# Reordering the tail of a state-space block and its expert layer, and fetching part of the next group's work into it

## The chip, the cores and the metric

The kernel runs on one core of a Trainium2 chip. The metric is the time of one execution on the device, in microseconds. The engines are called PE (TensorE, matrix multiplies), DVE (VectorE), ACT (ScalarE), POOL (GpSimd) and SP (the queue that issues transfers); they run side by side, each through its own list of instructions in order, and meet only at semaphores.

## The reference, cut to what matters

Four sequences of 512 tokens, width 128, pass through one layer: attention, experts, a state-space block, experts again. Each of the four adds to x, on a norm of x. The part that the change touches is this:

```python
def _L0_ffn_ref(x, gate_w, expert_w):
    scores = jnp.einsum('bsh,eh->bse', x, gate_w)
    onehot = jax.nn.one_hot(jnp.argmax(scores, axis=-1), 8, dtype=x.dtype)
    expert_out = jnp.einsum('bsh,efh->bsef', x, expert_w)      # all 8 experts
    return x + jnp.einsum('bsef,bse->bsf', expert_out, onehot)
...
# end of the state-space block
    y = _ssd(x * dt[..., None], A * dt, Bh, Ch).reshape(b, l, 256)
    y = y * _silu(z)
    y = (y - mean(y)) * rsqrt(var(y) + 1e-5) * norm_w + norm_b
    return y @ W_out
...
x = x + _L0_attn_a_ref(_layernorm(x), ...)
x = x + _L0_ffn_ref(_layernorm(x), gate_w, expert_w)           # layer f = 0
x = x + _L0_attn_b_ref(_layernorm(x), ...)
x = x + _L0_ffn_ref(_layernorm(x), gate_w, expert_w)           # layer f = 1
```

## The kernel before, in words

Attention for all four sequences comes first (some 342 us) and is not touched. The rest, the function `mix`, works on G = 2 groups of GB = 2 sequences (halves b = 0, 1). A sequence has NT = 4 tiles of 128 tokens, a group GT = 8 tiles. For each group g, in order: first norm (on `x_all`, by ACT, `first_apply`), first expert layer (f = 0), norm, state-space block, norm, second expert layer (f = 1), store. Each engine's order is written out by hand, and the waits are on semaphore counts; nothing is scheduled by a planner.

*An expert layer.* PE turns the normed tiles (`turn(k, b)`: four transposes into bank b; k = 0 is the group's first norm, 1 the norm before the state-space block, 2 the norm after it), ACT copies them to `xnT` (`turned_copy`), PE makes the gate scores (`gate_scores`), DVE the one-hot of the best expert (`argmax`, five small instructions). `experts(f, b)` computes 8 units per half: a unit u is one tile times four experts (128x512) into one of EX_BANKS = 6 banks in turn, so a unit waits until the unit six before it has been read. Units 0 to 3 of a half are experts 0 to 3 of its four tiles, 4 to 7 the other experts. OFF = 2 tiles of each half have their first four experts weighed by ACT (`weigh`, four instructions a tile into `weighed`), summed by POOL and added to `res` by POOL (`add_weighed`); POOL has added the normed x to `res` before that (`base`). DVE adds all the rest: `add_experts` walks three turns of eight instructions, (experts 0 to 3, tiles 0, 1), (4 to 7, tiles 0, 1), (4 to 7, tiles 2, 3), the two tiles taken alternately. The third turn waits for POOL (`off_ok`), as both write the same tiles of `res`.

*The tail of the state-space block.* A loop over the 8 tiles (n, "chunks") runs on all engines: PE `within(n)`, `turn_within(n - 1)`, `from_state(n - 1)`, `state_terms(n + 1)`, `log_decay(n + 2)`; DVE `states(n)`, `mixed(n + 1)`, `output(n - 1)`, `y_stats(n - 2)`; POOL gates y with z (`gated`). Then each half's y is normed (`y_spread` on DVE, `y_deviation` on ACT, `y_apply` on DVE), turned in pairs of tiles (`y_turn` on PE, `y_turned_copy` on ACT), multiplied by the output weights (`y_out` on PE), added to `res` (`add_out` on DVE), and normed for the experts (`norm_stats`, `deviation`, `norm_apply`).

*Towards the next group.* DVE takes the statistics of the next group's x in chunks 0 and 1 (`first_stats`), ACT the deviation, DVE the scale (`first_scale`), and ACT applies the norm after its last weighing. All this is done in the last group too, on a group that does not exist. PE transposes the next group's tiles after all experts and waits for `pass_ok`, a memset that DVE issues after its last add, before the next group's experts. POOL's `base(0, b)` of the next group writes `res`, so it waits until the stored output of the old group has left (`out_ok`).

Of the kernel before, what the change touches and what calls it, by code (L numbers as in the profile page):

```python
# [16 lines left out]
ALU = mybir.AluOpType  # L17
ACT = mybir.ActivationFunctionType
AX = mybir.AxisListType

P = 128
NB, N, D = 4, 512, 128
NT = N // P
# [774 lines left out]
def mix(nc, sem, psum, bank, cst, ident, eps, ones, o_all, x_all, w, w_ok, cum_parts, out):  # L798
# [26 lines left out]
    with ExitStack() as mem:  # L825
# [113 lines left out]
        with nc.Block() as block:  # L939
# [32 lines left out]
            def _(pool):  # L972
# [10 lines left out]
                for g in range(G):  # L983
# [12 lines left out]
                    def add_weighed(f, b):  # L996
                        q = (g * FFNS + f) * GB + b
                        half = E // 4
                        pool.wait_ge(wgh_ok, (q + 1) * OFF * E // 2)
                        nc.gpsimd.tensor_tensor(weighed[:, :, 0:half, :], weighed[:, :, 0:half, :], weighed[:, :, half:2 * half, :], ALU.add).then_inc(sum_ok, 1)  # L1000
                        pool.wait_ge(sum_ok, 2 * q + 1)
                        nc.gpsimd.tensor_tensor(weighed[:, :, 0, :], weighed[:, :, 0, :], weighed[:, :, 1, :], ALU.add).then_inc(sum_ok, 1)
                        pool.wait_ge(base_ok, q + 1)
                        pool.wait_ge(sum_ok, 2 * q + 2)
                        tiles = slice((b + 1) * NT - OFF, (b + 1) * NT)
                        nc.gpsimd.tensor_tensor(res[:, tiles, :], res[:, tiles, :], weighed[:, :, 0, :], ALU.add).then_inc(off_ok, 1)

# [51 lines left out]
            def _(dve):  # L1059
# [44 lines left out]
                for g in range(G):  # L1104
# [42 lines left out]
                    def add_experts(f, b, turns=(0, 1, 2)):  # L1147
                        q = (g * FFNS + f) * GB + b
                        dve.wait_ge(arg_ok, q * 5 + 5)
                        dve.wait_ge(base_ok, q + 1)  # L1150
                        for turn in turns:
                            k, tiles = TURNS[turn]
                            for e in range(E // 2):
                                for i, t in enumerate(tiles):
                                    n, u = b * NT + t, (b * 2 + k) * NT + t
                                    if e == 0:
                                        dve.wait_ge(ex_ok, (g * FFNS + f) * GT * 2 + u + 1)
                                        if t >= NT - OFF:
                                            dve.wait_ge(off_ok, q + 1)
                                    if e or k and t < NT - OFF:  # L1160
                                        dve.wait_ge(acc_ok, q * TERMS_B + turn * E + 2 * e + i - 1)
                                    nc.vector.scalar_tensor_tensor(  # L1162
                                        out=res[:, n, :], in0=bank[2 + u % EX_BANKS][:, e * D:(e + 1) * D],
                                        scalar=onehot[:, n, k * E // 2 + e:k * E // 2 + e + 1], in1=res[:, n, :],
                                        op0=ALU.mult, op1=ALU.add).then_inc(acc_ok, 1)
# [168 lines left out]
                    def add_out(b):  # L1334
                        dve.wait_ge(ba_ok, g * GB + b + 1)
                        dve.wait_ge(yw_ok, g * GB + b + 1)
                        nc.vector.tensor_tensor(res[:, b * NT:(b + 1) * NT, :], res[:, b * NT:(b + 1) * NT, :],
                                                bank[b].rearrange("p (t d) -> p t d", t=NT), ALU.add).then_inc(ywa_ok, 1)
                        dve.wait_ge(ywa_ok, g * GB + b + 1)
# [9 lines left out]
                    for n in range(GT):  # L1349
                        states(n)  # L1350
                        if n + 1 < GT:
                            mixed(n + 1)
                        if n >= 1:
                            output(n - 1)
                        if n >= 2:
                            y_stats(n - 2)

                        if n < GB:
                            dve.wait_ge(pja_ok, NB)
                            first_stats((g + 1) * GB + n, n, other)  # L1360

                        if n == GT - 2:
                            y_spread(0)
                        if n == GT - 1:
                            y_apply(0)
                    output(GT - 1)
                    y_stats(GT - 2)
                    add_out(0)
                    norm_stats(2, 0)
                    y_stats(GT - 1)  # L1370
                    y_spread(1)
                    norm_apply(2, 0)
                    y_apply(1)
                    argmax(1, 0)
                    add_out(1)
                    norm_stats(2, 1)
                    norm_apply(2, 1)
                    add_experts(1, 0)
                    argmax(1, 1)
                    for b in range(GB):  # L1380
                        first_scale((g + 1) * GB + b, b)
                    add_experts(1, 1)
                    dve.wait_ge(acc_ok, (g + 1) * FFNS * GB * TERMS_B)
                    nc.vector.memset(spare[:, 2 * GB:], 0.0).then_inc(pass_ok, 1)

            @block.scalar
            def _(act):
# [23 lines left out]
                for g in range(G):  # L1411
# [19 lines left out]

                    for b in range(GB):
                        turned_copy(0, b)
# [120 lines left out]
                    for p in range(GT // 4):  # L1554
                        y_turned_copy(p)
                    deviation(2, 0)
                    y_deviation(1)
                    for b in range(GB):
                        first_deviation((g + 1) * GB + b, b)
                    turned_copy(2, 0)  # L1560
                    for p in range(GT // 4, GT // 2):
                        y_turned_copy(p)
                    deviation(2, 1)
                    weigh(1, 0)
                    turned_copy(2, 1)
                    weigh(1, 1)
                    for b in range(GB):
                        first_apply((g + 1) * GB + b, b, GT - g * GT)

            @block.tensor  # L1570
            def _(pe):
# [25 lines left out]
                for g in range(G):  # L1597
                    def turn(k, b):
                        if k == 0:
                            pe.wait_ge(x0_ok, (g * GB + b + 1) * NT)  # L1600
                        else:
                            pe.wait_ge(xs_ok if k == 1 else xn_ok, (g * GB + b + 1) * NT)
# [12 lines left out]

                    def experts(f, b):
                        q0 = (g * FFNS + f) * GB
                        for n, k, u in expert_units(b):
                            if u >= EX_BANKS:
# [7 lines left out]

                    turn(0, 0)
                    gate_scores(0, 0)
                    turn(0, 1)  # L1630
                    pe.wait_ge(pass_ok, g + 1)
                    experts(0, 0)
# [190 lines left out]
                    pe.wait_ge(xd_ok, g * GT // 2 + GT // 2)  # L1823
                    pe.wait_ge(gm_ok, g * GB + GB)
                    for n in range(GT):
                        within(n)
# [5 lines left out]
                        if n + 2 < GT:  # L1832
                            log_decay(n + 2)
                    turn_within(GT - 1)
                    from_state(GT - 1)
                    def y_turn(b):
                        for p in range(b * NT // 2, (b + 1) * NT // 2):
                            pe.wait_ge(yn_ok, g * GT + 2 * p + 2)
                            for n in (2 * p, 2 * p + 1):
                                for k in range(2):  # L1840
                                    last = nc.tensor.transpose(bank[2 + p][:, (n % 2 * 2 + k) * P:(n % 2 * 2 + k + 1) * P], y[:, n, k * P:(k + 1) * P], ident)  # L1841
                            last.then_inc(yt_ok, 1)

                    def y_out(b):
                        for t in range(NT):
                            n = b * NT + t
                            pe.wait_ge(ytc_ok, g * GT // 2 + n // 2 + 1)
                            dst = bank[b][:, t * D:(t + 1) * D]
                            for k in range(2):
# [3 lines left out]

                    y_turn(0)
                    y_out(0)
                    turn(2, 0)
                    y_turn(1)
                    gate_scores(1, 0)
                    y_out(1)
                    experts(1, 0)  # L1860
                    turn(2, 1)
                    gate_scores(1, 1)
                    experts(1, 1)

# [35 lines left out]
```

## Time and profile before

| | us |
|---|---|
| median of 3 runs | 619.23 (619.23 to 621.39) |
| profiled execution, its time | 623.46 |
| profiled execution, span from first to last instruction | 621.7 |
| PE busy in it | 525.4 |
| DVE busy in it | 444.8 |
| ACT busy in it | 348.6 |
| POOL busy in it | 194.2 |

Durations and times of day below are of the profiled execution and count from the start of its span. Busy time is an average over stages that have different limits, so the rows are taken from the stages that the change touches. A row of a timeline gives the start, the duration of a run of like instructions, the engine, the line, the operation with output and inputs, the shape and the count; in brackets stands how long the engine was idle before it and what ended that.

### The profile page before, as it was taken

What the parts mean: (1) busy time and instruction counts of PE and PEld (TensorE: products, weight loads), DVE (VectorE), ACT (ScalarE), POOL (GpSimd) and SP (SyncE); (2) the same over time, 40 slices, a digit from 0 to 9 for tenths busy, and PEclk for the clock granted to TensorE, in tenths of its full rate; (3) what the DMA queues carried; (4) which work ended last, traced back from release to release, by engine and by line L of the source; (5) the groups of instructions that cost most, each with busy time, mean ns of one, the idle gap of its engine ahead of it and who ended that gap; (6) DMA issues with size and microseconds to landing.
All of it is one profiled execution on the core that took longest, in us unless ns stands there. A gap on an engine that the chain in (4) does not pass through costs nothing. (4 is left out here: it accounts for less than half of the span.)

```text
span 621.7 us, 20787 instructions
## 1 busy us (share of the span) xinstructions
PE 525.4 (85%) x7916; PEld 346.4 (56%) x7916; DVE 444.8 (72%) x1659; ACT 348.6 (56%) x755; POOL 194.2 (31%) x169
## 2 busy tenths in 40 slices
PE   3506999999999999999997696889959979789695
PEld 2304666666666666666664554555655436456462
DVE  6712767777677777777776468879867798789766
ACT  3602666666667666666665526676622546677323
POOL 4005513233332122333300513027812530068322
PEclk9956999999999999999999788989988998999969
DMA  6787543334444433344400810010000000100001
GB/s 162 221 236 178 150 111 93 82 98 123 123 119 114 111 93 98 88 117 123 121 6 3 229 26 0 9 30 4 3 0 18 17 1 2 28 13 4 1 2 34
DMA packets 40062, 46.49 MB, mean 75 GB/s; under 512 B 7057, under 2 KB 31313, under 8 KB 40017
## 3 DMA queue, kind: packets, MB, share of 16 engines
q1 hardware_dynamic: 39252, 44.61, 27.9%
q10 hardware_dynamic: 765, 1.28, 0.7%
q8 instruction: 29, 0.48, 0.3%
q14 instruction: 16, 0.13, 0.1%
HBM read 38.66 MB, written 7.21 MB: 74 GB/s over the span
## 5 line engine op out<-in xcount | busy, mean ns | idle before, releaser
L717 PE MATMUL psum<-rel,qd 128*32 128x256 f32 (+9 forms) x2048 | 126.2, 348 | 22.7 <-DMA ks<-k_parts 22.7
L554 POOL TENSOR_TENSOR qd<-qr,cst 128x512 f32<-128x512 f32 (+1 forms) x32 | 76.2, 2383 | 169.8 <-DMA qr<-q_late 149.7
L757 PE MATMUL psum<-cst,pr 128*128 128x128 f32 x640 | 98.3, 284 | 0.4 <-ACT pr L662 0.4
L671 ACT ACTIVATE pt<-psum 128x128 f32<-128x128 f32 (+3 forms) x128 | 55.7, 435 | 70.0 <-PE psum L757 66.9
L757 PEld LDWEIGHTS psum<-cst,pr 128*128 128x128 f32 x640 | 67.7, 140 | 27.9 <-issue 24.1
L620 DVE COPY pt<-psum 128x128 f32<-128x128 f32 (+3 forms) x128 | 62.4, 487 | 19.6 <-PE psum L757 18.7
L717 PEld LDWEIGHTS psum<-rel,qd 128*32 128x32 f32 x2048 | 45.6, 111 | 52.4 <-issue 41.3
L614 DVE TENSOR_REDUCE negm<-psum 128x1 f32<-128x32 f32 (+9 forms) x160 | 52.6, 340 | 27.0 <-PE psum L736 17.9
L730 PE MATMUL psum<-ks,qs 96*32 96x32 bf16 (+15 forms) x1024 | 68.8, 283 | 0.5 <-issue 0.5
L662 ACT ACTIVATE pr<-pr,negm 128x352 f32<-128x352 f32 (+2 forms) x96 | 59.0, 646 | 8.3 <-DVE negm L602 8.3
L1625 PE MATMUL psum<-ex_sb,c_xnT 128*128 128x512 f32 x128 | 60.1, 621 | 2.8 <-DVE res L1162 2.5
L665 ACT ACTIVATE pr<-psum,negm 128x32 f32<-128x32 f32 (+9 forms) x160 | 56.2, 404 | 7.7 <-DVE negm L614 6.9
L1162 DVE SCALAR_TENSOR_TENSOR res<-psum,onehot,res 128x128 f32<-128x128 f32 x192 | 51.8, 343 | 11.1 <-PE psum L1625 6.0
L771 PE MATMUL psum<-pt,vh 128*32 128x128 f32 x1280 | 48.0, 276 | 5.3 <-ACT pt L671 5.3
L602 DVE CUSTOM_DVE_ANT_0 pr<-psum,rr,negl 128x288 f32<-128x288 f32 x96 | 47.9, 512 | 2.1
L1028 POOL TENSOR_TENSOR lm<-lm,gm 128x1024 f32<-128x1024 f32 x16 | 37.7, 2358 | 19.3 <-ACT lm L1511 14.2
L1625 PEld LDWEIGHTS psum<-ex_sb,c_xnT 128*128 128x128 f32 x128 | 24.9, 202 | 32.4 <-issue 23.1
L678 ACT ACTIVATE rr<-psum 128x512 f32<-128x512 f32 x48 | 28.7, 597 | 22.6 <-PE psum L717 22.6
L730 PEld LDWEIGHTS psum<-ks,qs 96*32 96x32 bf16 x1024 | 30.8, 99 | 17.1 <-issue 1.2
L771 PEld LDWEIGHTS psum<-pt,vh 128*32 128x32 f32 x1280 | 32.2, 109 | 13.3 <-DVE pt L620 12.9
L1429 ACT ACTIVATE weighed<-psum,onehot 128x128 f32<-128x128 f32 x64 | 17.4, 383 | 28.1 <-PE psum L1625 15.5
L736 PE MATMUL psum<-mneg,msel 128*32 128x32 bf16 x640 | 32.1, 181 | 0.0
(192 smaller groups left out, 886.3 us busy)
## 6 DMA issues: line engine op xcount, KB each, us to landing
qr<-q_late SPq DMA_DIRECT2D x15, 768.0 KB, 6.8
rel<-in_relx SPq DMA_DIRECT2D x16, 272.0 KB, 6.4
qr<-q_late SPq DMA_DIRECT2D x15, 256.0 KB, 4.1
q_parts<-qpt SPq DMA_DIRECT2D x4, 768.0 KB, 6.1
cum_l<-in_head_sel SPq DMA_DIRECT2D x8, 384.0 KB, 7.9
qs<-q_parts SPq DMA_DIRECT2D x15, 192.0 KB
qs<-q_parts SPq DMA_DIRECT2D x15, 128.0 KB
k_parts<-kpt SPq DMA_DIRECT2D x12, 128.0 KB, 5.3
```

The lines of the kernel that those rows point to most:

```text
L554: nc.gpsimd.tensor_tensor(qd[i][:, blocks, :].rearrange("p k (b a) -> p b k a", a=QB), qr[i][:, :, :].rearrange("p b (k a) -> p b k a", a= ...
L614: nc.vector.tensor_reduce(negm[:, m % STEPS:m % STEPS + 1], s_bank[m % S_BANKS][:, 0:(n + 1) * TQ], AX.X, ALU.max, negate=True).then_inc(m ...
L620: nc.vector.tensor_copy(pt[t][:, :, r, :], t_bank[m % T_BANKS][:, 0:(t + 1) * P].rearrange("p (j m) -> p j m", m=P)).then_inc(ev[0], 1)
L662: nc.scalar.activation(pr[n][:, 0:(n + 1) * TQ], pr[n][:, 0:(n + 1) * TQ], ACT.Exp, bias=negm[:, m % STEPS:m % STEPS + 1], scale=-1.0).the ...
L665: nc.scalar.activation(pr[n][:, 0:(n + 1) * TQ], s_bank[m % S_BANKS][:, 0:(n + 1) * TQ], ACT.Exp, bias=negm[:, m % STEPS:m % STEPS + 1]).t ...
L671: nc.scalar.activation(pt[t][:, :, r, :], t_bank[m % T_BANKS][:, 0:(t + 1) * P].rearrange("p (j m) -> p j m", m=P), ACT.Copy).then_inc(ev[ ...
L717: last = nc.tensor.matmul(to[row:row + 32, 0:hi - lo], qd[i][:, first // QB, 32 * c:32 * c + 32], rel[i][:, N - first + lo:N - first + hi] ...
L730: last = nc.tensor.matmul(s[row:row + 32, 0:w], qs[i][:, c, 2 * first:2 * first + 2 * QB], ks[i][:, c, 0:w], start=n >= WIDE, stop=n >= WI ...
L757: last = nc.tensor.transpose(t_bank[m % T_BANKS][:, j * P:(j + 1) * P], pr[n][:, j * P:(j + 1) * P], ident)
L771: last = nc.tensor.matmul(o_bank[VW * b:VW * b + VW, t * P:(t + 1) * P], vh[i][:, b * NT + j, :], keys[:, :, place(b), :], start=(j == 0), ...
L1162: nc.vector.scalar_tensor_tensor(out=res[:, n, :], in0=bank[2 + u % EX_BANKS][:, e * D:(e + 1) * D], scalar=onehot[:, n, k * E // 2 + e:k ...
L1625: nc.tensor.matmul(bank[2 + u % EX_BANKS], tile(n), w.ex[:, 4 * k:4 * k + 4, :].rearrange("p e d -> p (e d)"), start=True, stop=True).then ...
```

## The change

PE, DVE and ACT get another order at the end of the state-space loop: y's first half is normed ahead of the last outputs and turned ahead of the last chunk's turn; y's second half is normed ahead of the residual norm of the first half; the pairs are turned and projected pair by pair, with the first half's turn for the experts between the last two pairs; the second half's turn stands inside the first half's experts. On POOL, `add_weighed` handles one tile at a time and `off_ok` counts tiles. If there is a next group, its first norm is applied and its first half transposed and copied inside the last experts, and PE's first experts of the next group wait for the banks instead of for `pass_ok`. If there is none, the first statistics, deviations, scales and the norm are left out, as is the memset.

```diff
 def add_weighed(f, b):
     q = (g * FFNS + f) * GB + b
     half = E // 4
-    pool.wait_ge(wgh_ok, (q + 1) * OFF * E // 2)
-    nc.gpsimd.tensor_tensor(weighed[:, :, 0:half, :], weighed[:, :, 0:half, :], weighed[:, :, half:2 * half, :], ALU.add).then_inc(sum_ok, 1)
-    pool.wait_ge(sum_ok, 2 * q + 1)
-    nc.gpsimd.tensor_tensor(weighed[:, :, 0, :], weighed[:, :, 0, :], weighed[:, :, 1, :], ALU.add).then_inc(sum_ok, 1)
     pool.wait_ge(base_ok, q + 1)
-    pool.wait_ge(sum_ok, 2 * q + 2)
-    tiles = slice((b + 1) * NT - OFF, (b + 1) * NT)
-    nc.gpsimd.tensor_tensor(res[:, tiles, :], res[:, tiles, :], weighed[:, :, 0, :], ALU.add).then_inc(off_ok, 1)
+    for j in range(OFF):
+        at = q * OFF + j
+        n = (b + 1) * NT - OFF + j
+        pool.wait_ge(wgh_ok, (at + 1) * E // 2)
+        nc.gpsimd.tensor_tensor(weighed[:, j, 0:half, :], weighed[:, j, 0:half, :], weighed[:, j, half:2 * half, :], ALU.add).then_inc(sum_ok, 1)
+        pool.wait_ge(sum_ok, 2 * at + 1)
+        nc.gpsimd.tensor_tensor(weighed[:, j, 0, :], weighed[:, j, 0, :], weighed[:, j, 1, :], ALU.add).then_inc(sum_ok, 1)
+        pool.wait_ge(sum_ok, 2 * at + 2)
+        nc.gpsimd.tensor_tensor(res[:, n, :], res[:, n, :], weighed[:, j, 0, :], ALU.add).then_inc(off_ok, 1)
@@ DVE, add_experts
                         if t >= NT - OFF:
-                            dve.wait_ge(off_ok, q + 1)
+                            dve.wait_ge(off_ok, q * OFF + t - (NT - OFF) + 1)
@@ DVE, add_out
-    dve.wait_ge(yw_ok, g * GB + b + 1)
+    dve.wait_ge(yw_ok, g * GT // 2 + (b + 1) * NT // 2)
@@ DVE, the loop over chunks and what follows
     for n in range(GT):
         states(n)
+        if n == GT - 1:
+            y_apply(0)
         if n + 1 < GT:
             mixed(n + 1)
...
-        if n < GB:
+        if n < GB and g + 1 < G:
             dve.wait_ge(pja_ok, NB)
             first_stats((g + 1) * GB + n, n, other)
         if n == GT - 2:
             y_spread(0)
-        if n == GT - 1:
-            y_apply(0)
     output(GT - 1)
     y_stats(GT - 2)
+    y_stats(GT - 1)
+    y_spread(1)
     add_out(0)
     norm_stats(2, 0)
-    y_stats(GT - 1)
-    y_spread(1)
+    y_apply(1)
     norm_apply(2, 0)
-    y_apply(1)
-    argmax(1, 0)
+    if g + 1 < G:
+        for b in range(GB):
+            first_scale((g + 1) * GB + b, b)
     add_out(1)
     norm_stats(2, 1)
+    argmax(1, 0)
     norm_apply(2, 1)
     add_experts(1, 0)
     argmax(1, 1)
-    for b in range(GB):
-        first_scale((g + 1) * GB + b, b)
     add_experts(1, 1)
-    dve.wait_ge(acc_ok, (g + 1) * FFNS * GB * TERMS_B)
-    nc.vector.memset(spare[:, 2 * GB:], 0.0).then_inc(pass_ok, 1)
@@ ACT
-    for b in range(GB):
+    for b in range(1 if g else 0, GB):
         turned_copy(0, b)
...
     for p in range(GT // 4):
         y_turned_copy(p)
+    y_deviation(1)
+    if g + 1 < G:
+        for b in range(GB):
+            first_deviation((g + 1) * GB + b, b)
     deviation(2, 0)
-    y_deviation(1)
-    for b in range(GB):
-        first_deviation((g + 1) * GB + b, b)
-    turned_copy(2, 0)
     for p in range(GT // 4, GT // 2):
         y_turned_copy(p)
+    turned_copy(2, 0)
     deviation(2, 1)
     weigh(1, 0)
     turned_copy(2, 1)
+    if g + 1 < G:
+        for b in range(GB):
+            act.wait_ge(base_ok, (g * FFNS + 1) * GB + b + 1)
+            first_apply((g + 1) * GB + b, b, GT)
+        act.wait_ge(t_ok, (g + 1) * TURNED * GB + 1)
+        nc.scalar.activation(xnT[:, 0, :], bank[0], ACT.Copy).then_inc(tc_ok, 1)
     weigh(1, 1)
-    for b in range(GB):
-        first_apply((g + 1) * GB + b, b, GT - g * GT)
@@ PE, turn and experts
         if k == 0:
             pe.wait_ge(x0_ok, (g * GB + b + 1) * NT)
+            if g:
+                pe.wait_ge(arg_ok, ((g * FFNS - 1) * GB + b) * 5 + 2)
...
-    def experts(f, b):
+    def experts(f, b, lo=0, hi=2 * NT):
         q0 = (g * FFNS + f) * GB
-        for n, k, u in expert_units(b):
+        for n, k, u in list(expert_units(b))[lo:hi]:
+            if u < EX_BANKS and g and f == 0:
+                held = 4 * NT - EX_BANKS + (u - 4 * NT) % EX_BANKS
+                by_vector, count = unit_read(held)
+                if by_vector:
+                    pe.wait_ge(acc_ok, (q0 - GB) * TERMS_B + count)
+                else:
+                    pe.wait_ge(wgh_ok, (q0 - GB) * OFF * E // 2 + count)
...
-    turn(0, 0)
+    if g == 0:
+        turn(0, 0)
     gate_scores(0, 0)
     turn(0, 1)
-    pe.wait_ge(pass_ok, g + 1)
+    if g == 0:
+        pe.wait_ge(pass_ok, 1)
@@ PE, the end of the state-space block (y_turn(p) and y_out(p) now handle one pair of tiles)
+    for p in range(GT // 4):
+        y_turn(p)
     turn_within(GT - 1)
     from_state(GT - 1)
...
-    y_turn(0)
     y_out(0)
+    y_out(1)
+    y_turn(2)
+    y_turn(3)
+    y_out(2)
     turn(2, 0)
-    y_turn(1)
+    y_out(3)
     gate_scores(1, 0)
-    y_out(1)
-    experts(1, 0)
+    experts(1, 0, 0, 6)
     turn(2, 1)
+    experts(1, 0, 6)
     gate_scores(1, 1)
-    experts(1, 1)
+    experts(1, 1, 0, 3)
+    if g + 1 < G:
+        turn(0, 0, g + 1)
+    experts(1, 1, 3)
```

## Rows read from the trace of the kernel before

**Rows 1.** The page, part 4: shares of the chain by engine

```profile
PE 21%; DVE 10%; ACT 6%; POOL 2%; SPq 2%; issue 2%; DMA 2%; POOLq 0%; DVEq 0%; ACTq 0%
```

**Rows 2.** Timeline of PE, one chunk and the tail of group 0

```profile
429.57 1.10 PE L1762 MATMUL psum<-c_turned,bt 128*128 128x256 f32 x4 [0.65 <-DVE st L1304]
...
450.54 0.60 PE L1799 MATMUL psum<-st,xbc 128*64 128x256 f32 x4
452.24 1.30 PE L1841 MATMUL psum<-cst,y 128*128 128x128 f32 x8 [1.10 <-DVE y L1331]
453.58 2.05 PE L1851 MATMUL psum<-wo_n,c_turned 128*128 128x128 f32 x16
459.75 0.79 PE L1604 MATMUL psum<-cst,c_xn 128*128 128x128 f32 x4 [4.12 <-DVE c_xn L1120]
461.57 1.97 PE L1841 MATMUL psum<-cst,y 128*128 128x128 f32 x8 [1.03 <-DVE y L1331]
463.33 1.72 PE L1613 MATMUL psum<-gate_sb,c_xnT 128*128 128x8 f32 x8
464.90 3.76 PE L1851 MATMUL psum<-wo_n,c_turned 128*128 128x128 f32 x16
468.45 8.00 PE L1625 MATMUL psum<-ex_sb,c_xnT 128*128 128x512 f32 x16
...
489.03 7.13 PE L1625 MATMUL psum<-ex_sb,c_xnT 128*128 128x512 f32 x16 [0.33 <-DVE c_spare L1384]
```

**Rows 3.** Windows: stretch, length, busy time (count) of each engine, PEclk, DMA share, GB/s

```profile
462.00:466.00 4.00, 4.00 (x21) 4.00 (x20) 0.94 (x6) 1.19 (x2) 0.00 (x0) 0.50 0.00 0
...
470.00:474.00 4.00, 4.00 (x10) 1.83 (x9) 3.56 (x19) 2.04 (x8) 1.28 (x1) 0.95 0.00 0
```

**Rows 4.** Timeline of DVE, tail of group 0 and first layer of group 1

```profile
451.29 1.54 DVE L1331 TENSOR_SCALAR y<-y,c_mv,c_rs 128x256 f32<-128x256 f32 x4
...
459.82 2.35 DVE L1331 TENSOR_SCALAR y<-y,c_mv,c_rs 128x256 f32<-128x256 f32 x4
...
468.76 0.69 DVE L1337 TENSOR_TENSOR res<-res,psum 128x512 f32<-128x512 f32 x1 [2.60 <-PE psum L1851]
...
471.14 0.18 DVE L1117 RECIPROCAL c_rs<-c_sd 128x4 f32<-128x4 f32 x1 [0.36 <-ACT c_sd L1415]
...
472.39 4.28 DVE L1162 SCALAR_TENSOR_TENSOR res<-psum,onehot,res 128x128 f32<-128x128 f32 x16
...
479.62 0.18 DVE L1137 TENSOR_REDUCE top<-psum 128x4 f32<-128x32 f32 x1
...
486.70 2.16 DVE L1162 SCALAR_TENSOR_TENSOR res<-psum,onehot,res 128x128 f32<-128x128 f32 x8 [0.88 <-POOL res L1006]
...
497.25 2.16 DVE L1162 SCALAR_TENSOR_TENSOR res<-psum,onehot,res 128x128 f32<-128x128 f32 x8 [0.87 <-POOL res L1006]
```

**Rows 5.** Timeline of POOL, the same stretch

```profile
459.77 1.27 POOL L994 TENSOR_TENSOR res<-res,c_xn 128x512 f32<-128x512 f32 x1 [5.28 <-DVE c_xn L1120]
...
491.19 1.27 POOL L991 TENSOR_TENSOR res<-x_all,c_xn 128x512 f32<-128x512 f32 x1 [3.38 <-DMA out<-res]
```

**Rows 6.** The instructions of line 1331: durations in ns, least/median/most

```profile
L1331 DVE TENSOR_SCALAR y<-y,c_mv,c_rs x16: 400/404/1376, 451.3 to 592.0; 128x256 f32<-128x256 f32 x16
```

**Rows 7.** Groups by line and shape, POOL: busy us, mean ns | idle before

```profile
L1000 POOL TENSOR_TENSOR weighed<-weighed 128x512 f32<-128x512 f32 x8 | 10.1, 1268 | 34.4 <-ACT weighed L1429 34.4
...
L1002 POOL TENSOR_TENSOR weighed<-weighed 128x256 f32<-128x256 f32 x8 | 5.8, 727 | 0.6
```

**Rows 8.** Timeline of ACT, end of group 0

```profile
483.42 3.20 ACT L1403 ACTIVATE c_xn<-x_all,first_offset,first_rs 128x128 f32<-128x128 f32 x8
```

**Rows 9.** The chain in order of time, group 1: start, us, what

```profile
556.63 0.78 DVE first_stats L1070 x4
557.54 0.28 DVE first_mv L1074 x3
```

**Rows 10.** The instructions of line 1625, as in rows 6

```profile
L1625 PE MATMUL psum<-ex_sb,c_xnT x128: 592/592/1061, 359.0 to 615.1; 128*128 128x512 f32 x128
```

More of the change, by code:

```diff
@@ L1597, in _, with turn @@
                 for g in range(G):
-                    def turn(k, b):
+                    def turn(k, b, g=g):
                         if k == 0:
                             pe.wait_ge(x0_ok, (g * GB + b + 1) * NT)
+                            if g:
+                                pe.wait_ge(arg_ok, ((g * FFNS - 1) * GB + b) * 5 + 2)
                         else:
@@ L1824, in _, with y_turn @@
                     pe.wait_ge(gm_ok, g * GB + GB)
+                    def y_turn(p):
+                        pe.wait_ge(yn_ok, g * GT + 2 * p + 2)
+                        for n in (2 * p, 2 * p + 1):
+                            for k in range(2):
+                                last = nc.tensor.transpose(bank[2 + p][:, (n % 2 * 2 + k) * P:(n % 2 * 2 + k + 1) * P], y[:, n, k * P:(k + 1) * P], ident)
+                        last.then_inc(yt_ok, 1)
                     for n in range(GT):
@@ L1833, in _, with y_out @@
                             log_decay(n + 2)
+                    for p in range(GT // 4):
+                        y_turn(p)
                     turn_within(GT - 1)
                     from_state(GT - 1)
[L1836 to L1848, printed above, removed]
+                    def y_out(p):
+                        b = 2 * p // NT
+                        pe.wait_ge(ytc_ok, g * GT // 2 + p + 1)
+                        for n in (2 * p, 2 * p + 1):
+                            dst = bank[b][:, n % NT * D:(n % NT + 1) * D]
                             for k in range(2):
```

## The prediction

> **What bounds the kernel now.** I read the page's chain first: it is spread thinly over the engines, PE leading [rows 1], so no engine is the bound and each stretch has to be taken by itself. The change touches the two tails, where a group's state-space output turns into its second expert layer, the layer's POOL sums, and the head of the next group. So I read each engine's timeline of group 0's tail; group 1's shows the same work later. It is a relay: PE projects, DVE norms, PE does the experts, ACT and POOL sum, DVE adds, each waiting for the one before. PE [rows 2] has a 4.12 us hole before the norm's transposes and then runs everything slowly: 16 projection matmuls take 2.05 us at 453.58 and 3.76 us at 464.90. The granted clock says why [rows 3]: 0.50 from 462 to 466, the 1.2 GHz level, and nearly full again from 470 on. DVE [rows 4] is idle 2.60 us before the second `add_out`, and stops 0.87 or 0.88 us for POOL in an `add_experts`. That is the slack: the tail's experts start at 468.45 on PE and 472.39 on DVE, because the second half's y is normed only after the first half's whole residual norm, and the next group's first norm waits until all is over.
>
> **The change part by part** (in group 0's own clock; all new times are estimates from the rows).
>
> *Front of the tail.* `y_apply(0)` now comes before `output(6)`: 1.54 us at about 448.6 instead of 451.29 [rows 4]. PE turns the two pairs (together 1.30 us at 452.24 now) before the last chunk's `turn_within` and `from_state`, which end at 452.2 instead of 451.14, and projects both pairs at once, 2.05 us, to 454.25 [rows 2]. `output(7)` starts at 452.25; it stood behind `y_apply(0)` until 452.8. Then 0.9 for its two instructions, 0.1 and 0.73 for POOL's gate (the price of a 256-wide product [rows 7]) and 0.8 for `y_stats(7)` and `y_spread(1)`: DVE reaches `add_out(0)` at 454.9, the projection being ready. Add and statistics are 2.0 (468.76 to 471.14 less a wait of 0.36): 456.9. `y_apply(1)` now goes first. It lasted 2.35 us at 459.82 against 1.54 for its twin; POOL's `base(1,0)` ran beside it, from 459.77 [rows 5], which in the new order comes later, so I take 1.54 and its reciprocal: tiles 4 and 5 are ready at 458.0, all at 458.7, and `norm_apply(2,0)` (1.25) ends at 460.0, about as before.
>
> One normalising instruction took 1376 ns against a median of 404 [rows 6]. The Trainium skill (SBUF — State Buffer, Who interferes with whom) says that such a DVE instruction and a GpSimd one share a port pair, and the second to start blocks until the first is done; the trace agrees here. By that rule the gain is the 10.4 us below; were the long instruction due to something else and stayed, each tail would be 0.8 longer and the gain 8.8. The rule also speaks against the new place of `first_scale`, beside `base(1,0)`; I cost that at nothing because DVE waits for PE's last projection there anyway, and at up to 1.2 us without that cover.
>
> *PE up to the experts.* PE is idle from 454.25 to 458.0, 3.75 us against 4.12 now, so I take the low clock again, with its prices in [rows 2]: 0.88 for each pair's transposes (1.76 from 461.57 to 463.33), 1.78 for each half of a projection (3.55 from 464.90 to 468.45), 0.88 for `turn(2,0)`, 1.57 for the scores (463.33 to 464.90). Two pairs, projection, turn, projection, scores: the experts start at 465.75, 2.7 us earlier, and the last projection ends at 464.4, where DVE had to wait until 468.76. At the high clock this would take about 2.5 us less (2.05 against 3.76 for the same 16 matmuls).
>
> *DVE up to the experts.* From the second `add_out` to the adds it is 468.76 to 472.39 now, 3.63 us. New: plus `argmax(1,0)`, five instructions of 0.2, 1.1 in all [rows 4], which used to run in a hole, less the 0.36 us wait for the deviation that it hides: 4.4. So `add_experts(1,0)` starts at 468.8: **3.6 us gained**.
>
> *GpSimd tile by tile.* Three instructions of 1.27, 0.73 and 0.72 become six. The 512- and 256-wide forms differ by 0.54 us [rows 7], so a 128-wide one should cost 0.46 (0.73 less half of 0.54): a tile is 0.73 + 0.46 + 0.46 and 0.2 between, 1.86; two are 3.7 against 2.94. The bounds for 128 wide are half of 0.73 and the whole. The first tile can start while ACT still weighs the second. DVE takes the tiles alternately, so it needs the second tile one instruction (0.27) after the first. In the tail's first half `base(1,1)` (1.27) stands ahead in POOL's queue, until 470.15; the tiles are done at 472.05 and 473.95, DVE wants the second at 473.4 and ends at 475.9 instead of 479.6: the stall stays near 0.6 instead of 0.87. In group 0's first layer POOL's queue is free: **0.4 gained**. If 128 wide cost 0.73, each of the five layers in which POOL is last would lose 1.05, 5 us in all.
>
> *Second half.* PE goes on from 465.75 with 16 units of 0.89 (7.13 us for eight at 489.03 [rows 2]), 0.3 for the rest of the low clock, two turns of 0.6 and the scores. Units 12 and 13 are there at 479.65 and 480.55, DVE having ended its first turn at 479.15, so PE is last there. In group 0 ACT's `first_apply` (3.20 us for eight [rows 8]) goes into ACT's hole from 472.7, but the copy of the next group's transpose stands ahead of `weigh(1,1)`; the transpose follows unit 10, at 477.25, so weighing starts at 478.5 instead of 477.45. POOL's second tile is done at 483.35 and DVE at 485.3 against 488.86: still **3.6** at the end of group 0. In group 1 nothing of this stands in the way, and four `first_scale` instructions are out: 484.3 in group 0's clock, **4.4 gained**.
>
> *Into group 1.* Now PE's experts begin at 489.03 behind a memset of DVE [rows 2], and the layer ends 10.55 us after the last add of the old group (497.25 + 2.16 against 486.70 + 2.16 [rows 4]). In the new order the transposes, scores and first units are done or under way. What is late next is POOL's `base(0,1)`: it waits for the output's DMA, 2.3 us behind the last add (its own start is 491.19 now [rows 5]), until 487.65, and with 1.27 and two tiles POOL is done at 492.7. DVE ends at 494.65, 9.35 behind the last add: **1.2 more**. Group 1's chain starts from there, so all of it shifts.
>
> *Left-overs of the last group.* The statistics of a group that doesn't exist stand in DVE's chain once, at 556.63, 0.78 and 0.28 [rows 9]; PE has a wait of 0.65 behind their like in group 0 at 429.57 [rows 2]. Between 0.65 and 1.06 I take **0.8**. The last `first_apply` and the memset lie beside the end: nothing.
>
> **Sum.** 3.6 + 1.2 + 0.8 + 4.4 + 0.4 = 10.4 us off the profiled execution's 623.46 (span 621.7 and 1.76 around it): 613.1. The median of the runs shown is 619.23, 0.993 of the profiled one; by that ratio 608.9.
>
> **Rivals.**
> *PE keeps the high clock* through both tails: the hole is shorter than now, and the work behind it unbroken. Then the last projection ends near 462 and DVE begins the experts 2.45 us sooner, twice: 15.3 off, 604.0. Against it: this kind of hole brought the low clock in both tails. A low stretch that ends sooner lies between.
> *POOL is last in every layer*: 128-wide instructions at 0.73 us, 5 us given back, 613.9. Against it stands the step between the widths [rows 7].
> *The work moves but not the end*: the tail is bound by DVE's own queue, where 16 adds take 4.28 us and 8 take 2.16, and none of that goes away. Against it: DVE's holes of 2.60 and 0.88 alone make 3.5 [rows 4]. It would give 618 to 620.
> *The other side: the low clock lasts through the experts.* Two turns now stand inside the expert layer; their waits for xn and for the first norm could hold up PE so that the clock stays at 1.2 GHz until the tail ends. An expert matmul has 1061 ns at low against 592 at high [rows 10], 0.47 more, and 64 stand in the two tails. It decides from 22 of them on (10.4 / 0.47) beyond those slow today; all would cost 30 and give 638, half 624. Against it: I find no wait over 1 us in front of either turn, and today the clock rose while PE did this same work.
>
> **How the numbers follow.** As forecast, low clock in front of the experts: 0.55. High clock: 0.20. POOL: 0.14. No move: 0.06. Slower: 0.05. 0.5%, 3.1 us, is about what a measurement of this kernel can tell from no change: faster 0.89, same 0.06, slower 0.05. The lower end is the high-clock case with 128-wide sums at half of 0.73, of which PE then lets 2 us through: 602. The upper end is the POOL case with a y normalisation that stays long (1.6): 615.5. That leaves out the last two cases and the corners of the others.
>
> **What would show it.** `add_experts(1,0)` begins 17.2 us after the last `from_state` begins, instead of 21.9; a 128-wide sum lasts 0.46, both `y_apply` 1.54; PE's first expert matmul of group 1 comes 5 us sooner; POOL's `base(0,1)` and its sums are what DVE waits for in group 1's first layer; group 1 has no first statistics. Wrong would be: a low clock beyond 470, stalls of DVE for POOL over 1.5 us in each layer, or PE waiting for `x0_ok` before the moved turn.

## The result, and the profile after

The changed kernel takes 605.16 us (median of 4 runs, 601.84 to 607.22) against 619.62 before: a ratio of 0.974, interval 0.969 to 0.979. A second measurement gave 605.42 and 0.974 (0.971 to 0.977). Forecast was 608.9, within 602.0 to 615.5, so the direction and the range held; the forecast gain was 1.7%, the measured one 2.6%. What has to be explained is the 0.9% by which the forecast fell short.

The profiled execution has a span of 603.1 us against 621.7. To see where the 18.6 us lie, cut both traces at the same instructions:

| stage | before | after | difference | forecast |
|---|---|---|---|---|
| start of the span to attention's last transposes | 340.57 | 337.64 | -2.9 | 0 |
| to the second `argmax` of group 0 | 29.72 | 29.58 | -0.1 | -0.4 |
| to the seventh `from_state` of group 0 | 79.02 | 78.30 | -0.7 | 0 |
| tail of group 0: to its last add | 39.55 | 32.83 | -6.7 | -3.6 |
| boundary: to the end of group 1's first half layer | 10.55 | 9.11 | -1.4 | -1.2 |
| to the seventh `from_state` of group 1 | 80.15 | 79.80 | -0.4 | -0.8 |
| tail of group 1: to its last add | 39.43 | 33.18 | -6.3 | -4.4 |

The first row is no work of the change: attention is the same code, and that stage ended between 337.15 and 339.90 in the profiled executions below. Nor is the third row: a low stretch of PE's clock at 412.4 to 415.8 of the old trace is missing in the new one, and a second profile of the changed kernel had 79.83 us there. The tails hold nearly all of the gain and nearly all of the miss.

PE's timeline of group 0's tail answers to [rows 2]. Its columns are start, duration, engine, line, operation, output and inputs, shape, count, and the idle time ahead with its cause.

```profile
447.60 0.60 PE L1816 MATMUL psum<-st,xbc 128*64 128x256 f32 x4
448.13 2.05 PE L1870 MATMUL psum<-wo_n,c_turned 128*128 128x128 f32 x16
453.66 1.61 PE L1846 MATMUL psum<-cst,y 128*128 128x128 f32 x8 [3.48 <-DVE y L1333]
455.06 2.01 PE L1870 MATMUL psum<-wo_n,c_turned 128*128 128x128 f32 x8
...
457.73 1.15 PE L1870 MATMUL psum<-wo_n,c_turned 128*128 128x128 f32 x8
...
459.53 5.40 PE L1640 MATMUL psum<-ex_sb,c_xnT 128*128 128x512 f32 x12
...
470.39 0.60 PE L1612 MATMUL psum<-cst,c_xn 128*128 128x128 f32 x4
470.83 4.46 PE L1640 MATMUL psum<-ex_sb,c_xnT 128*128 128x512 f32 x10
...
476.40 7.16 PE L1640 MATMUL psum<-ex_sb,c_xnT 128*128 128x512 f32 x16
```

The hole is 3.48 us (forecast 3.75). Behind it the same half projection takes 2.01 us at 455.06 and 1.15 at 457.73, so the clock rose between them. In the old tail PE was slow from the hole until 470; here the experts run fast from their first instruction. Group 1's first experts start 30.9 us behind the seventh `from_state` instead of 39.7.

The windows (stretch, its length, busy time and count of PE, PE's weight loads, DVE, ACT and POOL, then the granted clock) answer to [rows 3]: group 0's tail first, then group 1's.

```profile
454.00:458.00 4.00, 4.00 (x21) 3.64 (x20) 3.03 (x10) 1.23 (x3) 1.27 (x1) 0.57 0.00 0
458.00:462.00 4.00, 4.00 (x22) 2.76 (x22) 2.80 (x16) 0.86 (x2) 0.00 (x0) 1.00 0.03 6
...
574.00:578.00 4.00, 2.60 (x11) 2.37 (x12) 3.11 (x16) 1.49 (x3) 0.69 (x1) 0.50 0.01 4
578.00:582.00 4.00, 4.00 (x26) 4.00 (x25) 0.49 (x1) 0.60 (x1) 0.57 (x1) 0.65 0.00 0
```

The low level, 1.2 GHz, lasts 3.4 us in group 0 and 6.8 in group 1, against 10.2 in each tail before.

DVE's timeline of group 0's tail and of group 1's first half layer answers to [rows 4].

```profile
444.75 1.44 DVE L1333 TENSOR_SCALAR y<-y,c_mv,c_rs 128x256 f32<-128x256 f32 x4
...
452.87 1.38 DVE L1333 TENSOR_SCALAR y<-y,c_mv,c_rs 128x256 f32<-128x256 f32 x4
...
455.61 1.25 DVE L1083 SCALAR_TENSOR_TENSOR first_offset<-first_mv,first_rs 128x4 f32<-128x4 f32 x1
...
458.98 0.69 DVE L1339 TENSOR_TENSOR res<-res,psum 128x512 f32<-128x512 f32 x1 [1.85 <-PE psum L1870]
...
463.13 4.47 DVE L1164 SCALAR_TENSOR_TENSOR res<-psum,onehot,res 128x128 f32<-128x128 f32 x17
468.16 1.90 DVE L1164 SCALAR_TENSOR_TENSOR res<-psum,onehot,res 128x128 f32<-128x128 f32 x7 [0.56 <-POOL res L1008]
...
476.45 1.90 DVE L1164 SCALAR_TENSOR_TENSOR res<-psum,onehot,res 128x128 f32<-128x128 f32 x7 [0.68 <-POOL res L1008]
...
485.55 1.91 DVE L1164 SCALAR_TENSOR_TENSOR res<-psum,onehot,res 128x128 f32<-128x128 f32 x7 [1.39 <-POOL res L1008]
```

`y_apply(1)` is down from 2.35 to 1.38 us. The instruction that had been long, the first of the four, ended at 461.19 in the old trace, 0.15 us behind POOL's `base(1,0)`; now the first of `y_apply(0)` ends 0.15 us behind POOL's gate of y, and its row is 1.44 long. `first_scale`, four columns wide, now takes 1.25 us beside POOL's `base(1,0)`; it is covered, because DVE waits another 1.85 for PE. The third turn takes one instruction (the 17th) and then waits for POOL's second tile, as worked out.

POOL's timeline of the same stretch answers to [rows 5]; the third row, `base(0,1)`, waits for the output's transfer.

```profile
455.56 1.27 POOL L994 TENSOR_TENSOR res<-res,c_xn 128x512 f32<-128x512 f32 x1 [5.57 <-DVE c_xn L1122]
...
467.07 0.46 POOL L1006 TENSOR_TENSOR weighed<-weighed 128x128 f32<-128x128 f32 x1
...
480.69 1.27 POOL L991 TENSOR_TENSOR res<-x_all,c_xn 128x512 f32<-128x512 f32 x1 [3.11 <-DMA out<-res]
```

The left-overs of the last group show in PE's pitch from group 1's third to its fourth chunk. Timeline of PE before, then after:

```profile
556.94 1.10 PE L1779 MATMUL psum<-lm,xb 128*32 128x64 f32 x64
...
562.10 1.10 PE L1779 MATMUL psum<-lm,xb 128*32 128x64 f32 x64
```

```profile
545.79 1.10 PE L1796 MATMUL psum<-lm,xb 128*32 128x64 f32 x64
...
549.79 1.10 PE L1796 MATMUL psum<-lm,xb 128*32 128x64 f32 x64
```

5.16 us became 4.00, 1.16 less (forecast 0.8). In group 0, which keeps its statistics, the same pitch stayed: 4.88 and 4.89. The whole stage shows less of it, as low-clock stretches lie elsewhere in it than before.

### The profile page after: what moved, and what is told of

Its sections match the earlier page's. It is cut to its first block and busy times, and to the rows that moved or that the text cites. A ratio compares the mean times of both kernels' runs of the same rounds, so it can differ in the third digit from the quotient of the medians.

```text
span 603.1 us, 20781 instructions
## 1 busy us (share of the span) xinstructions
PE 519.4 (86%) x7916; PEld 342.0 (57%) x7916; DVE 440.9 (73%) x1635; ACT 345.0 (57%) x745; POOL 198.0 (33%) x193
## 5 line engine op out<-in xcount | busy, mean ns | idle before, releaser
L1640 PEld LDWEIGHTS psum<-ex_sb,c_xnT 128*128 128x128 f32 x128 | 24.0, 197 | 30.5 <-issue 20.7
```

What stands on the lines that cost most here:

```text
L1640: nc.tensor.matmul(bank[2 + u % EX_BANKS], tile(n), w.ex[:, 4 * k:4 * k + 4, :].rearrange("p e d -> p (e d)"), start=True, stop=True).then ...
```

## The experiments

All are edits of the changed kernel; the diffs are shortened, some of their lines joined, and the comments in them added. "Tails" are the fourth and last stages of the table, 32.83 and 33.18 us in the changed kernel; times of single points count from the seventh `from_state` of their group.

**The tail's order undone** (PE, DVE and ACT as before the change, the rest kept):

```diff
-    y_out(0); y_out(1); y_turn(2); y_turn(3); y_out(2); turn(2, 0); y_out(3)
-    gate_scores(1, 0); experts(1, 0, 0, 6); turn(2, 1); experts(1, 0, 6)
+    y_out(0); y_out(1); turn(2, 0); y_turn(2); y_turn(3); gate_scores(1, 0)
+    y_out(2); y_out(3); experts(1, 0); turn(2, 1)
```

> The changed kernel with the old order at the end of the state-space loop on PE, DVE and ACT (first half of y normed after the last outputs but one, second half after the residual norm, both pairs of a half turned and projected together, the second half's turn behind the first half's experts). The rest of the change stays. My theory: the order carries nearly all of the gain in the tails, so both tails return to 38 to 39.5 us, PE's low clock lasts about 10 us in each again, and the kernel is 10 to 13 us slower than the changed one. Rival (the other edits carry the tails): tails of 35 us or less, under 5 us slower than the changed kernel.

Measured: 618.48 us, 0.995 (0.993 to 0.997) of the kernel before; tails 39.96 and 38.80, boundary 9.12. Timeline of DVE and windows of this kernel:

```profile
458.31 2.35 DVE L1333 TENSOR_SCALAR y<-y,c_mv,c_rs 128x256 f32<-128x256 f32 x4
...
467.25 0.69 DVE L1339 TENSOR_TENSOR res<-res,psum 128x512 f32<-128x512 f32 x1 [2.60 <-PE psum L1870]
```

```profile
458.00:462.00 4.00, 2.60 (x14) 2.36 (x14) 3.11 (x10) 1.19 (x2) 1.27 (x1) 0.62 0.01 2
462.00:466.00 4.00, 4.00 (x21) 4.00 (x20) 0.95 (x5) 0.60 (x1) 0.00 (x0) 0.50 0.00 0
466.00:470.00 4.00, 4.00 (x11) 2.33 (x10) 2.27 (x12) 0.30 (x1) 0.00 (x0) 0.60 0.02 4
```

The long `y_apply(1)`, the 2.60 us wait and the long low clock are all back. The order carries the gain of the tails; the 0.5% that is left of the whole gain is the rest of the change. No run has the old order at the high clock, so how much of the 7.1 and 5.6 us between the tails of the two orders is the longer low stretch (10.2 us in each tail here) stays open.

**First half of y back in its place** (`y_apply(0)` behind `output(6)`, its pairs turned behind the last `from_state`):

```diff
-        if n == GT - 1: y_apply(0)          # ahead of output(6)
+        if n == GT - 1: y_apply(0)          # behind y_stats(5)
```

> The changed kernel with the first half of y back in its old place only: normed after output(6), its pairs turned behind the last chunk's from_state. The rest of the new order stays. My theory: the first add_out moves back from 5.27 to 6.43 us behind the seventh from_state, and since everything behind it in the tail hangs on it, both tails grow by 1.0 to 1.4 us (34 to 34.5 us); 2 to 3 us slower than the changed kernel in all. Rival: the move was hidden, tails within 0.4 us of 32.83 and 33.18.

Measured: 606.87 us, 0.976 (0.973 to 0.980); tails 32.70 and 33.74. By these numbers the rival was right in group 0. But the trace shows why: the first `add_out` came at 6.43, as I expected, and PE's hole, now 3.00 us, brought no low clock in group 0.

```profile
457.28 1.30 PE L1846 MATMUL psum<-cst,y 128*128 128x128 f32 x8 [3.00 <-DVE y L1333]
458.63 1.16 PE L1870 MATMUL psum<-wo_n,c_turned 128*128 128x128 f32 x8
```

Beside the kernel with fillers below, which has no low clock in its tails either (31.51), the edit costs 1.2 in group 0. In group 1 the low stretch was 3.4 us; beside the kernel with the late first norm below, whose tail of group 1 runs the changed kernel's code with a low stretch of 3.4 too (32.64), it costs 1.1. So the move is worth about what I said, and in group 0 the clock gave as much back. The total cannot tell it from the changed kernel.

**Second half of y back behind the residual norm:**

```diff
-    y_apply(1)
     norm_apply(2, 0)
+    y_apply(1)
```

with `turn(2, 0)` ahead of the last two pairs on PE, and its copy on ACT.

> The changed kernel with the second half of y back behind the residual norm of the first half only: y_apply(1) after norm_apply(2,0) on DVE, the first half's turn ahead of the last two pairs on PE, its copy ahead of theirs on ACT. My theory: this is the larger part of the order: y_apply(1) stands beside POOL's base(1,0) again and lasts 2.3 instead of 1.4 us, the last projection ends 3 to 4 us later, and both tails grow by 2.5 to 4 us (35.5 to 37); 5 to 8 us slower than the changed kernel. Rival (the pairwise projection and the first half carry it): tails under 34 us.

Measured: 611.06 us, 0.982 (0.977 to 0.987); tails 34.78 and 35.43, longer by 1.95 and 2.25, below the 2.5 to 4 expected, but the largest of the single moves. Group 1's low stretch was 6.8 us, as in the changed kernel; group 0's was 6.8 against 3.4, so part of its 1.95 may be the clock. The row is 2.34 again, beside POOL's base; timelines of DVE and POOL:

```profile
458.42 2.34 DVE L1333 TENSOR_SCALAR y<-y,c_mv,c_rs 128x256 f32<-128x256 f32 x4
...
464.79 0.69 DVE L1339 TENSOR_TENSOR res<-res,psum 128x512 f32<-128x512 f32 x1 [3.46 <-PE psum L1870]
```

```profile
458.38 1.27 POOL L994 TENSOR_TENSOR res<-res,c_xn 128x512 f32<-128x512 f32 x1 [4.55 <-DVE c_xn L1122]
```

**The second half's turn behind the first half's experts:**

```diff
-    experts(1, 0, 0, 6); turn(2, 1); experts(1, 0, 6)
+    experts(1, 0); turn(2, 1)
```

> The changed kernel with the second half's turn behind all experts of the first half again. My theory: the second half's scores are ready 2 us before DVE asks for them, so this costs 0 to 0.5 us a tail, nothing that the measurement can tell. Rival: PE is what the second half of the tail hangs on, 1 to 1.9 us in each tail.

Measured: 606.91 us, 0.977 (0.973 to 0.980); tails 34.15 and 33.58. My expectation fell: the edit costs 1.3 in group 0, and 0.9 in group 1 beside a tail with the same low stretch (3.4 us: 32.64, see the late first norm below), so the rival was right or nearly so. DVE now stops for PE in the second half.

```profile
475.07 0.35 DVE L1164 SCALAR_TENSOR_TENSOR res<-psum,onehot,res 128x128 f32<-128x128 f32 x1 [0.84 <-PE psum L1640]
475.92 2.16 DVE L1164 SCALAR_TENSOR_TENSOR res<-psum,onehot,res 128x128 f32<-128x128 f32 x8 [0.51 <-PE psum L1640]
```

The scores were ready in time; what was late are the units behind them. PE is only just ahead of DVE in that half, which matters below.

Beside tails with low stretches of like length, the three single moves cost 1.2 and 1.1 us, at most 1.95 and 2.25, and 1.3 and 0.9 in groups 0 and 1. Together that is at most some 4.5 and 4.3 of the 7.1 and 5.6 of the whole order. The rest was not taken apart; the longer low stretch and the projection pair by pair are in it.

**POOL's sums whole again** (three instructions for both tiles, `off_ok` one count):

```diff
-    for j in range(OFF): # 0.73 + 0.46 + 0.46 a tile
+    # both tiles: 1.27 + 0.73 + 0.72
```

> The changed kernel with POOL's sums whole again, as before the change (three instructions for both tiles). The tail below is the time from the start of the seventh from_state of a group to the last add of its second expert layer: 39.55 and 39.43 us before the change, 32.83 and 33.18 with it; the boundary is from there to the end of the next group's first half layer: 10.55 and 9.10. My theory: the sums tile by tile are nearly a wash. In each layer whole sums end 0.7 us earlier after the last weighing, but DVE's third turn needs the first tile too; by the changed kernel's rows group 0's first half layer loses 0.4, the second half of each tail 0.6, the others about 0: 1.0 to 1.8 us slower than the changed kernel. Rival (the sums carry the gain that I under-estimated): 4 to 6 us slower, with stalls of DVE for POOL of 2 us or more in each tail.

Measured: 606.23 us, 0.971 (0.965 to 0.977): no difference from the changed kernel. Tails 33.10 and 33.74, longer by 0.3 and 0.6; boundary 8.78, shorter by 0.3. In the second half of each tail alone, from its `argmax` to the last add, whole sums cost 0.76 and 0.64, as expected; the first halves and the boundary give some of it back. A wash in the total, even more so than expected; nothing of the miss lies here.

**The next group's first norm back behind the experts** (ACT's norm and copy go with it):

```diff
-    experts(1, 1, 0, 3); turn(0, 0, g + 1); experts(1, 1, 3)
+    experts(1, 1)                           # turn(0, 0) at the next group's head
```

> The changed kernel with the next group's first norm, transposes and copy back behind the last experts (ACT applies the norm after its last weighing, PE turns the first half at the head of the next group); the waits on banks instead of the memset stay. My theory: what bounds the first layer of group 1 is POOL's base(0,1), which waits for the transfer of the output, and the units that wait for DVE; so the early norm is worth 0 to 0.7 us only, and the boundary goes from 9.10 to at most 9.8. Rival (the work put inside the experts is what shortens the boundary): the boundary returns to 10.5 or more, 1.4 to 3 us slower than the changed kernel. The tail of group 0 should be 0 to 0.5 us shorter, as nothing stands ahead of the last weighing.

Measured: 605.34 us, 0.973 (0.966 to 0.980), tail of group 0 32.08, boundary 11.64. The total shows nothing, the stage does: the rival was right there. PE waits for the copy at the head, and the low clock of 478 to 482 follows; timeline of PE:

```profile
477.74 1.25 PE L1619 MATMUL psum<-gate_sb,c_xnT 128*128 128x8 f32 x8 [1.35 <-ACT c_xnT L1420]
...
479.73 8.10 PE L1638 MATMUL psum<-ex_sb,c_xnT 128*128 128x512 f32 x16
```

So the early norm is worth 2.5 us at the boundary and costs 0.75 in group 0's tail, where it stands ahead of the last weighing.

**PE kept busy in the tail's hole:**

```diff
     y_out(1)
+    for _ in range(24):
+        nc.tensor.transpose(bank[DEC_BANK][:, 0:P], ident, ident)
     y_turn(2)
```

> The changed kernel with 24 transposes of the identity into an unused bank in PE's hole before the second half of y is turned (about 3.1 us of work in a hole of 3.5), so that PE does not idle there; the results are not read. My theory: the low clock (3.7 us in group 0's tail, 6.6 in group 1's) goes away in both tails, and since PE's second projection is what DVE waits for, 1 to 2 us come out of group 0's tail and 2 to 3 of group 1's: tails of about 31 us, 3 to 5 us faster than the changed kernel. Rival (DVE's own queue bounds the tail by now): granted clock 1.00 throughout, but tails within 0.7 us of 32.83 and 33.18. Second rival: the clock falls all the same, later, inside the experts, and the tails get longer.

Measured: 602.86 us, 0.966 (0.960 to 0.972); tails 31.51 and 31.04. The granted clock is 1.00 throughout both, and DVE's wait before the second `add_out` is 0.45 instead of 1.85; windows of both tails and DVE's row:

```profile
454.00:458.00 4.00, 3.10 (x24) 2.40 (x23) 3.85 (x20) 1.48 (x5) 0.00 (x0) 1.00 0.00 0
...
576.00:580.00 4.00, 3.91 (x31) 3.45 (x32) 1.85 (x8) 1.79 (x3) 1.27 (x1) 1.00 0.00 0
```

```profile
460.39 0.69 DVE L1339 TENSOR_TENSOR res<-res,psum 128x512 f32<-128x512 f32 x1 [0.45 <-PE psum L1870]
```

The low clock that was left, 3.4 and 6.8 us of it, cost 1.3 us in group 0's tail and 2.1 in group 1's.

**PE kept busy in other holes too.** 14 more such transposes ahead of `turn(1, 1)` and of `log_decay(0)` in each group, run twice:

> The changed kernel with the 24 filler transposes in the tail and 14 more (about 1.8 us) in two other holes of PE in each group: ahead of the second half's turn before the state-space block (hole 2.07 us) and ahead of the first log_decay (2.17 us). My theory: the low clock that follows these holes (about 7 and 3.5 us in each group at most) goes, and as PE is on the chain in these stretches, 1 to 2 us come out of each group's middle: 2 to 4 us faster than the fillers of the tail alone. Rival: DVE and the transfers carry these stretches, less than 1 us; or the fillers are in the way of the work behind them, slower.

> The kernel with fillers in the tail and in two holes of each group's middle, timed on the same chip as the changed kernel. My theory (PE's low clock is what the remaining difference was): 4 to 6 us faster than the changed kernel (tails 31.5 and 31.0, middles 2 us shorter each, less what the changed kernel loses only in some executions). Rival (the difference between chips and executions made it): within 2 us of the changed kernel.

Measured: 599.50 us, 0.965 (0.958 to 0.972), and 599.95, 0.965 (0.962 to 0.969), the second time beside the changed kernel itself:

> The changed kernel, unaltered, timed again beside the kernels with fillers. Expected: the ratio to the kernel before of the first measurement, 0.974, within 0.005; tails near 32.8 and 33.2 us with one low stretch each, if the low clock falls alike.

which took 605.42, 0.974 (0.971 to 0.977), with tails of 32.77 and 33.15. So the fillers gain 5.5 us on it. The stages between the layers (rows 3 and 6 of the table) went to 78.2 and 77.0 in the first run and 78.7 and 77.2 in the second, from 80.2 and 79.0 with fillers in the tail alone; but without fillers there they lay between 78.3 and 80.5, and between 77.1 and 79.8, in the profiles of this case. Yet the two sets of fillers have the same ratio to the kernel before, 0.966 and 0.965, measured apart; how much the middle ones add to the total stays open.

**And at the head of group 0**, 11 ahead of the first transposes and 20 ahead of the first scores:

> The same kernel with 31 more filler transposes at the head of group 0, in the holes ahead of the first transposes (1.67 us) and of the first scores (2.9 us). My theory: the low clock of 7 us there (from about 354 on) goes or shortens; PE leads DVE in that layer, so 1 to 2 us come out of the stage up to the second argmax: 1 to 2 us faster than the kernel without them. Rival: nothing, as ACT and POOL set that layer's pace.

Measured: 596.04 us, 0.959 (0.956 to 0.962), the fastest, 3.9 less than without them on the same chip. The stage up to the second `argmax` is 25.44 us, against 28.3 to 30.5 in the others and 30.43 in the second run of the kernel without them. But 2.3 of those 5.0 us lie ahead of the first filler, where a low stretch of that run (6.8 us from 340.4 on) is missing, as it is in two kernels above that have no fillers there. From the last matmuls ahead of the fillers to the second `argmax` it is 16.8 us, against 19.1 to 20.4 in the others: that, 2.7 beside the second run, is what the traces show for these fillers. Windows of the changed kernel, then of this one:

```profile
354.00:358.00 4.00, 4.00 (x14) 3.03 (x15) 0.95 (x5) 0.60 (x1) 0.54 (x1) 0.50 0.58 143
```

```profile
352.00:356.00 4.00, 4.00 (x18) 2.33 (x18) 2.38 (x11) 0.76 (x2) 0.42 (x1) 1.00 0.94 240
```

## Why the prediction was right, and where it was not

- *Front of the tail.* Right in kind, 0.5 us too late in each tail: y's second half is turned 8.14 us behind the seventh `from_state`, forecast 8.7 (458.0 less the old start, 449.31). `y_apply(1)` took 1.38, and it took 2.34 again when it was put back beside POOL's base. The rule of the Trainium skill (SBUF — State Buffer, Who interferes with whom) held for both edits that it speaks of: `first_scale`, put beside `base(1,0)`, took 1.25 us and ended as it did, and was covered.
- *PE up to the experts: the step that failed.* "So I take the low clock again, with its prices" put the second `add_out` at 15.1 us (464.4; its own terms add up to 464.2). It came at 13.46 and 14.25, and without any low clock at 12.08. That is the 15.1 less the front's 0.5 and the 2.5 that the prediction put on the low clock, so the prices were right and the length was wrong. I had taken the low clock of the old tail for the whole of the new one's front; it fell, but rose again after 3.4 and 6.8 us instead of 10.2. Beyond the front's 0.5 this is 1.1 us in group 0 and 0.3 in group 1.
- *Second half.* Forecast: PE last, 9.4 and 8.4 us from the second `argmax` to the last add. Measured: 8.4 and 7.9, DVE waiting for POOL only. This follows from the step before: the experts began 14.0 and 14.8 us behind `from_state` instead of 16.4, and then PE was ahead. That PE is the next bound was true: delayed by one turn, it stopped DVE.
- *DVE up to the experts* and the first half's adds came 0.25 to 0.3 us shorter each. With the above, the misses add up to 3.1 in group 0's tail (0.5 + 1.1 + 0.25 + 0.25 + 1.0) and 1.8 in group 1's (0.5 + 0.3 + 0.3 + 0.25 + 0.45).
- *GpSimd tile by tile.* 0.46 us for 128 columns, as worked out from the two widths, and a wash. The 0.4 forecast for group 0's first layer is not shown: its stage was 0.1 shorter in one profile of the changed kernel and 0.4 in the other, while low stretches at other places moved it between 28.3 and 30.5 in the kernels above.
- *Into group 1.* 1.4 for 1.2, and DVE waits for `base(0,1)` and its sums (1.39), as forecast. PE's first experts of group 1 came 8.8 us sooner (behind the seventh `from_state`) instead of 5; 3.1 of the 3.8 between is the miss of the tail. The undoing shows that without the early norm the boundary would not have got shorter but longer.
- *Left-overs.* 1.16 for 0.8.
- *Rivals.* The high clock in both tails (604.0) is nearest to the measured median, but it isn't what happened: the clock fell, and a shorter low stretch and a faster rest came to nearly the same, by luck. The case between, "a low stretch that ends sooner", was named without a time or a chance of its own; it is the one that came. The low clock did not reach the experts of the tails, POOL is not last by more than 1.4 us anywhere, and the end did move.

## What to carry to other kernels

A stretch of relays is shortened by moving what the next engine waits for ahead of what nobody waits for yet. When a hole of PE gets shorter, price the work behind it at both clock levels and for a low stretch of several lengths, as the old length need not return. Where a hole cannot be closed, harmless matmuls in it can be worth more than half of what a reordering gains: 135 of them in all took the time from 605.42 to 596.04 us here, another 1.5% after the 2.6% of the change.

## What the runs showed of the hardware

- PE's low clock is not set by the program alone. Behind the same hole of 2.07 us near 379 the low stretch lasted 3.4 us, from 382.8 on, in the changed kernel's first profile, and 6.8 us, from 380.8 on, in its second. Windows of the first, then of the second:

```profile
380.00:384.00 4.00, 3.16 (x17) 2.63 (x18) 3.85 (x8) 2.65 (x4) 1.27 (x1) 0.85 0.00 0
384.00:388.00 4.00, 4.00 (x14) 3.20 (x13) 3.29 (x6) 3.55 (x6) 0.00 (x0) 0.72 0.00 0
```

```profile
380.00:384.00 4.00, 3.04 (x14) 2.68 (x15) 3.71 (x8) 2.76 (x4) 1.27 (x1) 0.60 0.00 0
384.00:388.00 4.00, 4.00 (x12) 3.23 (x11) 3.31 (x6) 2.89 (x4) 0.00 (x0) 0.55 0.00 0
```

- Behind holes of 3.00 to 3.49 us in a tail it lasted 0, 3.4 or 6.8 us, behind those of 4.34 us 6.8, and behind those of 4.11 or 4.12 us 10.2. A comparison of two orders by total time mixes this in.
- Transposes of the identity mostly keep the clock up. With 24 of them in the tail's hole of 3.48 us the granted clock stayed at 1.00 in all eight tails of four profiles. The two middle holes of each group, 2.07 to 2.17 us long, were followed by low stretches of 3.4 or 6.8 us in three of four cases with fillers in the tail alone; with 14 in each, in one of twelve, in group 0 of the second run:

```profile
384.00:388.00 4.00, 4.00 (x13) 3.29 (x13) 3.34 (x6) 2.69 (x5) 0.00 (x0) 0.59 0.00 0
```

- The largest such gain in one stage was at the head, where PE seemed to have time: 2.7 us, as the first layer ran its experts at the high clock (16 of them in 7.03 us, against 8.67 in the second run without these fillers).
